# Weighing of the values at the end of a slot, staging of the biases between the second and third bank, output copies half a slot later

**Trace summary.** The page is one execution under the profiler, slowest core; times in us unless marked ns, Lnnn a source line. Parts: engine busy times, 40 slices in busy tenths (PEclk is TensorE's granted clock), DMA queues, the critical chain, the costliest instruction groups (busy, mean ns, idle before and its releaser), DMA issues.

```text
span 542.6 us, 12867 instructions
## 1 busy us (share of the span) xinstructions
PE 474.8 (88%) x4692; PEld 240.5 (44%) x4692; DVE 436.4 (80%) x1117; ACT 390.3 (72%) x733; POOL 210.2 (39%) x435
## 2 busy tenths in 40 slices
PE   0888438898999999999999999999999999989656
PEld 0344213344545555554445545454555555434423
DVE  5775646898899898989889898988989899827474
ACT  0684332457889898898889898888989678779234
POOL 6810056865533534353454435344443330300030
PEclk9989555659999999999999999999999999999958
DMA  4003899798968877897787799778777700000011
GB/s 123 1 0 130 232 319 347 250 301 285 311 208 257 267 231 223 260 297 220 241 260 239 221 251 297 224 239 279 231 221 216 239 21 3 2 4 1 0 40 39
DMA packets 82280, 102.17 MB, mean 188 GB/s; under 512 B 4890, under 2 KB 78330, under 8 KB 82218
## 3 DMA queue, kind: packets, MB, share of 16 engines
q1 hardware_dynamic: 81426, 100.86, 60.0%
q10 hardware_dynamic: 792, 0.50, 0.3%
HBM read 61.52 MB, written 39.44 MB: 186 GB/s over the span
## 4 chain that ended last, share of the span: by engine, by line
PE 65%; DMA 13%; DVE 10%; ACT 4%; SPq 3%; POOL 3%; issue 2%; DVEq 0%; ACTq 0%; POOLq 0%
PE ps L1258 20%; PE ps L1237 13%; PE ps L1246 12%; PE ps L1219 7%; DMA qe_dram<-qe_stage 5%; PE ps L1143 4%; DMA q<-max_row 4%; PE ps L1203 3%; ACT probs L804 2%; DMA bias<-qe_dram 2%; PE ps L1275 2%; DVE bias L892 1%; DVE far_max L1025 1%; SPq L454 1%; PE ps L1119 1%
## 5 line engine op out<-in xcount | busy, mean ns | idle before, releaser
L804 ACT ACTIVATE probs<-ps 128x512 f32<-128x512 f32 x512 | 278.5, 616 | 56.1 <-PE ps L1246 55.9
L1025 DVE TENSOR_REDUCE far_max<-ps 128x1 f32<-128x512 f32 x256 | 174.3, 688 | 20.7 <-PE ps L1219 18.3
L1219 PE MATMUL ps<-k,q 48*128 48x256 bf16 (+3 forms) x928 | 179.4, 295 | 8.4 <-DVE near_max L1022 8.0
L1022 DVE CUSTOM_DVE_ANT_0 score_copy<-ps,bias 128x512 bf16<-128x512 f32 x256 | 166.4, 686 | 19.2 <-PE ps L1219 10.4
L1246 PE MATMUL ps<-q,k 51*128 51x512 bf16 (+3 forms) x704 | 157.5, 321 | 0.6 <-ACT probs L804 0.6
L1237 PEld LDWEIGHTS ps<-ident,bias 64*128 64x128 f32 x1408 | 110.6, 139 | 86.2 <-ACT probs L804 78.0
L1237 PE MATMUL ps<-ident,bias 64*128 64x64 f32 x1408 | 136.5, 230 | 9.5 <-ACT probs L804 6.1
L1258 PE MATMUL ps<-probs,v_all 128*32 128x512 f32 x1024 | 136.4, 605 | 0.4 <-ACT probs L804 0.4
L797 ACT COPY qe_stage<-ps 128x512 f32<-128x512 f32 x128 | 74.0, 585 | 45.2 <-PE ps L1203 28.2
L615 POOL TENSOR_SCALAR_AFFINE_SELECT bias<-bias 128x384 f32<-128x384 f32 (+1 forms) x64 | 37.0, 578 | 140.6 <-DMA bias<-qe_dram 140.4
L1219 PEld LDWEIGHTS ps<-k,q 48*128 48x128 bf16 x928 | 69.8, 95 | 28.2 <-DVE near_max L1022 13.1
(11 more groups left out here) (102 smaller groups left out, 362.8 us busy)
## 6 DMA issues: line engine op xcount, KB each, us to landing
bias<-qe_dram SPq DMA_DIRECT2D x64, 768.0 KB, 6.8
qe_dram<-qe_stage SPq DMA_DIRECT2D x64, 512.0 KB, 8.1
q<-q_rows SPq DMA_DIRECT2D x32, 192.0 KB, 7.6
k<-k_rows SPq DMA_DIRECT2D x32, 102.0 KB
bias<-in_x SPq DMA_DIRECT2D x2, 512.0 KB, 5.8
out<-bias SPq DMA_DIRECT2D x4, 256.0 KB, 2.7
q_rows<-bias SPq DMA_DIRECT2D x1, 768.0 KB, 3.6
q_rows<-late_rows SPq DMA_DIRECT2D x1, 768.0 KB, 4.9
```

Of the source, the lines that this page charges most:

```text
L804: act.activation(probs[:, 4 * (n % 2) + t, :], ps[:, from_bank, :], ACT.Exp).then_inc(t_freed, 1)
L1022: dve.tensor_tensor_reduce(score_copy[:, t, :], ps[:, from_bank, :], bias[:, s, h, qt, :], 1.0, -3.0e38, ALU.add, ALU.max, near_max[:, par ...
L1025: dve.tensor_reduce(far_max[:, par, tile:tile + 1], ps[:, from_bank, :], AX_X, ALU.max).then_inc(s_freed, 1)
L1219: yield pe.matmul(ps[:, entry[1], P * place:P * (place + count)], q_set[rows, s, h, P * qt:P * qt + P], k_set[rows, ks, variant, P * kt:P ...
```

**Old kernel.**

- three runs: 547.86, 548.45, 544.07 us; median 547.86 us
- profiled execution: 544.35 us, span 542.6 us
- TensorE (PE) busy: 474.8 us, 88% of the span
- VectorE (DVE) busy: 436.4 us, 80%
- ScalarE (ACT) busy: 390.3 us, 72%
- GpSimd (POOL) busy: 210.2 us, 39%
- mean granted TensorE clock: 0.929 of full speed

**Computes.**

```python
x = x + 0.5 * ffn(layernorm(x))
x = x + attention(layernorm(x))   # B 2, T 1024, H 16 heads of 8, G 4 groups of keys and values
x = x + 0.5 * ffn(layernorm(x))

def attention(x):
    q = heads(x @ Wq.T) * (1 / 8) ** 0.5
    k, v = grouped(x @ Wk.T), grouped(x @ Wv.T)
    dist = clip(key - query, -127, 127) + 127
    scores = q @ k.T + q @ E[dist].T          # bias by distance, constant beyond 127
    return (softmax(scores) @ v) @ Wo.T

def ffn(x):                                   # M 64 channels, 16 hidden units of each
    s = x @ Win + bin_
    h = relu(s[..., None] * W1 + b1)
    return (einsum("btmh,mh->btm", h, W2) + b2) @ Wout + bout
```

**Change tried.** Three things move. In TensorE's order `weigh(n - 1)` goes from before bank t = 3 of slot n to the end of the slot, but for the last one. `qe`, with its ring entry and its staging on ScalarE, goes from the start of a slot to between t = 1 and t = 2. The copy of a unit's outputs goes from the end of the slot after the unit to before that staging in the slot behind it. No instruction is added or removed, and every bank ring keeps its banks; the rings' entries are assigned in the new order.

```diff
--- before.py
+++ after.py
@@ -64,6 +64,8 @@
 Q_FIRST = 16
 SLOTS = UNITS * QT
 
+QE_PLACE = 2
+
 AT_SLOT = SLOTS - Q_LEAD
 NORM_SLOT = SLOTS - S_LEAD - 1
 XNT_SLOT = NORM_SLOT + 3
@@ -105,11 +107,11 @@
         t_entry(("qe", j), T_EARLY)
     for n in range(-S_LEAD, SLOTS + 2):
         banks = T_EARLY if n < 0 else T_BANKS if n < XNT_SLOT else T_LATE
-        if Q_FIRST <= n + Q_LEAD < SLOTS:
-            t_entry(("qe", n + Q_LEAD), banks)
         if n in (AT_SLOT, AT_SLOT + 1):
             t_entry(("at", n - AT_SLOT), banks)
         for t in range(4):
+            if t == QE_PLACE and Q_FIRST <= n + Q_LEAD < SLOTS:
+                t_entry(("qe", n + Q_LEAD), banks)
             if 0 <= n < SLOTS:
                 t_entry(("exp", n, t), banks)
             if t == 3:
@@ -818,8 +820,6 @@
                 act.copy(dst, ps[:, from_bank, :].rearrange("p (e t q) -> p e t q", e=2, t=4)).then_inc(t_freed, 1)
 
             def slot(n):
-                if Q_FIRST <= n + Q_LEAD < SLOTS:
-                    stage_qe(n + Q_LEAD)
                 if n in (AT_SLOT, AT_SLOT + 1):
                     attention_rows(n - AT_SLOT)
                 if n == -S_LEAD + 1:
@@ -836,17 +836,20 @@
                 for t in range(4):
                     if t == 2:
                         relus(2, relus_of(n)[:1])
+                    if t == QE_PLACE:
+                        if n > QT and n % QT == 1:
+                            copy_out(n // QT - 1)
+                        if Q_FIRST <= n + Q_LEAD < SLOTS:
+                            stage_qe(n + Q_LEAD)
                     if 0 <= n < SLOTS:
                         exponents(n, t)
                 relus(2, relus_of(n)[1:])
                 if n == XNT_SLOT:
                     xn_t_copy(4)
-                if n >= QT and n % QT == 0:
-                    copy_out(n // QT - 1)
 
             for j in range(Q_FIRST):
                 stage_qe(j)
-            for n in range(-S_LEAD, SLOTS + 1):
+            for n in range(-S_LEAD, SLOTS + 2):
                 slot(n)
 
             act.wait_ge(at_in_psum, 1)
@@ -1308,8 +1311,6 @@
                     last_scored.then_inc(s_filled, 1)
 
             def slot(n):
-                if Q_FIRST <= n + Q_LEAD < SLOTS:
-                    qe(n + Q_LEAD)
                 if n == AT_SLOT:
                     pe.wait_ge(attn_ready, QT)
                     pe.wait_ge(s_freed, S_AT["out", QT - 1][0] + 1)
@@ -1321,8 +1322,10 @@
                     pe.wait_ge(max_rows_placed, 32 * (n // QT + 1))
                     pe.wait_ge(bias_ready, 4 * (n // QT) + 4)
                 for t in range(4):
+                    if t == QE_PLACE and Q_FIRST <= n + Q_LEAD < SLOTS:
+                        qe(n + Q_LEAD)
                     if t == 3:
-                        if 1 <= n <= SLOTS:
+                        if n == SLOTS:
                             weigh(n - 1)
                         if (n + M_LEAD) % QT == 0 and 0 <= n + M_LEAD < SLOTS:
                             max_to_rows((n + M_LEAD) // QT)
@@ -1335,6 +1338,8 @@
                             wait_bank(pe, entry)
                             project_out(c, entry[1], s_filled)
                     together(n, t)
+                if 1 <= n < SLOTS:
+                    weigh(n - 1)
                 if n == -S_LEAD:
                     transposes(3)
                 if n == -S_LEAD + 2:
```

**Estimate beforehand.** In attention ScalarE, VectorE and TensorE were taken as nearly full, TensorE most, bound in a ring of banks. Levelled slots (-20 us) and the copy's stall (+15) summed to -5 us: 543 us, range 530 to 556.

**Effect.** Slower: a run takes 3.7% more time than it did.

The changed kernel takes 567.31 us (median of 4 runs, 566.08 to 567.45) against 546.75 us before (4 runs, 544.07 to 548.45). The ratio is 1.0373, 95% interval 1.0328 to 1.0419: 20.6 us slower. The profiled execution took 567.39 us, span 565.5 us.

What follows compares the result with a forecast made beforehand.

Steps and rivals of the forecast that it cites:

- That ScalarE waits for the bank behind the weighing: In four attention slots of eight ScalarE idles 0.42 to 0.83 us before the fourth exponential, whose bank fills behind the weighing.
- The stall of the late copy: TensorE, ready to transpose a unit's outputs, waits about 1.0 us for ScalarE's moved output copy, 15 times: 15 us lost.
- The gain of 20 us from levelled slots: Attention slots become alike, long ones nearing the 2.72 us pitch: about 1.3 us per unit, some 20 us for 16 units.
- the 0.3 us of the turned maxima: Part of ScalarE's idle time before fourth exponentials, taken to stay after the change: 0.3 us per unit off 1.66.
- The bad case: Slots gain only half, stall with refill costs 1.2 us: +8 us, 556 us; slower by over 1% had chance 0.22.

**Why the prediction was wrong.**

Forecast were 543 us, from 20 us gained by slots of more equal length and 15 us lost to a stall; measured were 567.3 us, 20.6 slower than before. The loss came as forecast and the gain did not. Slot 0 to slot 7 are here the slots of a unit by key tile; a slot runs from its first exponential to the next slot's, and a unit from one output copy to the next.

**The main cause of the loss.** The output copy, moved behind the second exponential of the slot in which TensorE needs it, makes TensorE wait once per unit, 15 times. With that copy alone put back the changed kernel took 552.0 us instead of 567.3, 0.9% above the kernel before instead of 3.7%, and the unit 23.69 us instead of 24.80. With that copy alone moved in the kernel before, it took 564.9 us instead of 546.7. In the changed kernel's trace TensorE is idle 1.09 us ahead of the outputs' transposes, and ScalarE 1.14 us ahead of the next slot's first exponential.

**That ScalarE waits for the bank behind the weighing: right.** Before the change ScalarE idled 0.42 to 0.83 us ahead of its fourth exponential in slots 4 to 7, and 0.17 to 0.19 in slots 1 to 3. The prediction counted slot 0 with these; it has no such gap. After the change the idle time stands ahead of the first exponential in six of eight slots, 0.17 to 0.72 us and 1.14 behind the late copy; one gap of 0.24 us ahead of a fourth is left, in slot 5.

**The stall of the late copy, put at 1.0 us per unit and 15 us: right in mechanism and size.** 1.09 us of idle TensorE and 15.3 us for the whole kernel were measured. The reason given also held: ScalarE has two exponentials and the copy in front of TensorE's transposes. Counted from the slot's first exponential, TensorE was ready after 0.62 us (0.8 was forecast), the copy ended after 1.56 (1.65) and the transposes began 0.15 later (0.2). TensorE stood still, as its matmuls keep their order. The Trainium skill says so in "PSUM — Partial Sum Buffer", section "Engine vs sequencer instructions": matmuls start and complete in program order. The trace of the changed kernel agrees: from 319.93 to 321.02 us no matmul ran, though those of the fourth bank needed no output copy.

**The gain of 20 us from levelled slots: this step failed.** With weighing and staging moved and the copy in its old place the unit takes 23.69 us, as before; the 1.3 us per unit that was forecast is 0.00. Three things went wrong in it, beside the factor of 16, as the length read for a unit holds only up to the twelfth output copy.

- It took idle time of ScalarE as time to be gained in all of slots 4 to 7. Only slot 6 shows a gain by itself, 3.22 to 2.84 us, 0.38 of 0.50 forecast. Slot 7 stayed, 2.97 to 3.00 us, and slots 4 and 5 together too, 6.36 to 6.33. That slot 7 stayed because the new ring holds the same exponential, the same 1.06 us of weighing and as many transposes is argued and was not tested.
- It let the 0.3 us of the turned maxima "stay". They did not: before, the weighing stood ahead of the transpose of the maxima and GpSimd finished them beneath it. Now TensorE reaches it first and waits 0.33 us. Putting that transpose behind the weighing again, with the output copy in its old place, took the unit from 23.69 to 23.06 us and the kernel from 0.9% above the kernel before to level with it. All of this 0.63 us lies in slots 4 and 5, whose gain had been eaten: 0.61 us was forecast for these two (0.42 and 0.83 of idle time, less 0.17 each and less the 0.3).
- It left out the 0.66 us of output transposes in slot 1. Before, ScalarE worked off three exponentials (312.58 to 314.20 us) while TensorE weighed and transposed (312.38 to 314.04), and idled only 0.19 us. In the new order slot 1 is longer even with the copy in its old place: 3.24 against 2.77 us, 0.47 per unit. With these transposes of the changed kernel moved to slot 2, slots 2 and 3 took 5.98 us together instead of 5.40, so a good half of a microsecond goes with the transposes.

**The bad case, half the gain and a stall of 1.2 us for 556 us: right in direction, too small.** It kept 10 us of gain. With none, its own stall would have given 547 + 18 = 565 us. That this is near the measured 567.3 is in part luck: the stall in the changed kernel cost 15.3 us, not 18, and some 5 us more were lost that no step named.

Some 5 us of the 20.6 are not the copy's. With the weighing alone moved the kernel took 555.7 us, and with the staging moved too 552.0. The steady units don't hold these 5 us, as their length is the one of before. The last four units do in part: from twelfth to last output copy the kernel with weighing and staging moved takes 103.7 us against 99.3 before. With the weighing in its old place for the last 27 slots, which stage no biases, the kernel was level with the one before (547.3 us), but its trace shows only 1.2 us of that there. How much lies in the last slots and how much in a start that varies was not settled.

**What to carry to other kernels.**

When a long instruction is moved within an engine's order, list what finished beneath it. What stood behind it had its length as cover, here 1.06 us of weighing over GpSimd's maxima, and loses that without any line of the diff naming it. A copy that another engine waits for belongs where its producer is done and its first reader has not come; moving the reader helps only in part if a second reader stands next, as the 0.57 us at the bank's next use showed. Idle time ahead of an instruction is not yet a gain: here 1.3 us per unit of it gave nothing on balance. Measure the period of the repeated unit, which from one steady unit to the next mostly repeated to some 0.02 us where whole runs spread by several us. And measure the stretches outside it too: a unit shorter by 0.63 us gained 6.6 us up to the twelfth unit and left the whole kernel no faster, as the last four units gave 6.1 us back.

**What the runs showed that was not expected.**

- With a wait of TensorE of 0.33 us removed, the unit was 0.63 us shorter. With it went 0.25 us of ScalarE's idle time in slot 5, 0.26 of 0.72 ahead of slot 6, and VectorE's 0.93 us ahead of its first scores of slot 6. The edit also moved the transpose of the maxima and VectorE's part of it, so not all of the 0.63 us need be the wait's.
- The same late copy cost 1.11 us per unit in the changed order and 1.37 us in the order before.
- The granted clock went different ways in the start of two kernels whose instructions were the same up to there: from 80 to 120 us it was 0.59 in both, so mostly the lower level of 1.2 GHz, and from 120 to 130 us 0.96 and 0.93. From 130 to 140 us it was 0.73 in one, where TensorE was busy 7.96 of 10 us, and 1.00 in the other, where it was busy 8.98. The first output copy then came at 149.44 and 143.74 us. Kernels that differ by 5 us need many runs, or a period read from the trace.
- The granted clock also fell for some us near the end of attention in some executions, to 0.82 and 0.84 in two stretches of 10 us in one and to 0.66 in one stretch in another, and not in the kernel before, so that the last units of one execution each compare badly.
